# Two transformer layers with expert routing: attention, layer and routing in one planned order per round, with three small jobs moved between engines

**Trace summary.** How to read it: one execution, slowest core, us unless ns; L and a number is a source line. 1 busy time by engine, 2 the same in 40 slices (tenths; PEclk the granted TensorE clock), 3 DMA queues, 4 the chain that set the end, 5 groups by cost and what they waited for, 6 DMA issues and landing times. The chain is left out here.

```text
span 2232.8 us, 33185 instructions
## 1 busy us (share of the span) xinstructions
PE 1900.6 (85%) x11444; PEld 1154.7 (52%) x11444; DVE 1153.0 (52%) x2778; ACT 877.1 (39%) x1727; POOL 541.6 (24%) x607
## 2 busy tenths in 40 slices
PE   4988699999768999987799998879972999999990
PEld 2556443556644345665334566634451666666660
DVE  3656586566758666595766649676730000000004
ACT  1444245555422665542155554315641222222212
POOL 3203220213321022151111206121035233333220
PEclk8899799999878999998799999879985999999995
DMA  5600222440112416010340621034014233333215
GB/s 163 80 2 1 65 35 35 57 60 3 38 36 42 58 25 82 13 38 21 58 58 2 85 34 39 1 57 58 2 35 138 56 71 70 70 67 69 61 19 160
DMA packets 88054, 115.12 MB, mean 52 GB/s; under 512 B 15200, under 2 KB 61216, under 8 KB 87728
## 3 DMA queue, kind: packets, MB, share of 16 engines
q1 hardware_dynamic: 73040, 96.07, 21.5%
q0 software_dynamic: 14848, 16.85, 4.6%
HBM read 40.72 MB, written 21.38 MB: 28 GB/s over the span
## 5 line engine op out<-in xcount | busy, mean ns | idle before, releaser
L523 ACT ACTIVATE b_probs<-b_psum 128x512 f32<-128x512 f32 (+3 forms) x896 | 425.7, 541 | 277.4 <-PE b_psum L482 267.9
L610 DVE TENSOR_REDUCE b_mneg<-b_psum 128x2 f32<-128x384 f32 (+5 forms) x608 | 339.1, 594 | 195.5 <-PE b_psum L461 190.7
L461 PE MATMUL b_psum<-b_qk 96*128 96x192 bf16 (+4 forms) x1280 | 323.3, 326 | 15.1 <-DMA b_qk<-b_split 10.4
L482 PE MATMUL b_psum<-b_qk 99*128 99x192 bf16 (+5 forms) x1344 | 292.6, 289 | 5.2 <-ACT b_probs L523 2.9
L639 POOL TENSOR_TENSOR b_rot<-b_product 128x128 f32<-128x128 f32 x256 | 110.7, 462 | 689.1 <-DVE b_product L590 583.6
L1510 DVE TENSOR_TENSOR b_ye<-b_psum,b_b2b 128x512 f32<-128x512 f32 x32 | 22.1, 692 | 428.5 <-PE b_psum L1465 428.5
L493 PE MATMUL b_psum<-b_probs,b_v 128*32 128x192 f32 (+5 forms) x2688 | 230.3, 422 | 0.0
L1465 PE MATMUL b_psum<-b_w,b_hid 128*128 128x256 f32 x1024 | 222.4, 379 | 0.8 <-ACT b_hid L1489 0.8
L1456 PE MATMUL b_psum<-b_xgt,b_w 128*128 128x512 f32 x512 | 221.2, 592 | 0.0
L1489 ACT ACTIVATE b_hid<-b_psum,b_b 128x512 f32<-128x512 f32 x128 | 88.0, 687 | 317.4 <-PE b_psum L1456 317.4
L428 PE MATMUL b_psum<-b_wqkv,b_xt 128*128 128x384 f32 x512 | 199.1, 525 | 14.6 <-issue 10.2
(11 more groups left out here) (212 smaller groups left out, 2555.2 us busy)
## 6 DMA issues: line engine op xcount, KB each, us to landing
b_qk<-b_split SPq DMA_DIRECT2D x324, 128.0 KB, 5.7
b_w<-in_W SPq DMA_DIRECT2D x16, 1024.0 KB, 7.7
b_qk<-b_split SPq DMA_DIRECT2D x120, 64.0 KB, 2.5
b_src<-in_x SPq DMA_DIRECT2D x4, 1024.0 KB, 5.8
before_last_norm<-b_x SPq DMA_DIRECT2D x4, 1024.0 KB, 4.5
normed<-b_qk SPq DMA_DIRECT2D x4, 1024.0 KB, 4.4
b_rows<-before_last_norm SPq DMA_DIRECT2D x8, 512.0 KB, 7.7
out<-b_rows SPq DMA_DIRECT2D x8, 512.0 KB, 3.0
```

Source lines behind the costliest of these rows:

```text
L461: ins = pe.matmul(out[:, i, :], q[0:KS, h, P * t:P * t + P], q[0:KS, HG + h, a:e], start=not last, stop=True, skip_group_check=True)
L482: ins = pe.matmul(out[:, i, :], q[0:KM, HG + h, P * t:P * t + P], q[0:KM, h, a:e], start=not first, stop=True, skip_group_check=True)
L523: act.activation(probs_of((g, h2, t))[:, heads[0]:heads[-1] + 1, a - BANK * h2:e - BANK * h2], bank, ACT.Exp, scale=SCALE).then_inc(s.exp_ ...
L610: dve.tensor_reduce(out, in_bank(("max",) + x[1:], heads, e - a), AX.X, ALU.max, negate=True).then_inc(s.max_read, 1)
```

**Old kernel.**

| | before |
|---|---|
| time, median of three runs | 2237.52 us |
| profiled execution: time, span | 2234.63 us, 2232.8 us |
| mean granted clock of TensorE | 0.91 of full speed |
| TensorE busy | 1900.6 us (85%) |
| VectorE busy | 1153.0 us (52%) |
| ScalarE busy | 877.1 us (39%) |
| GpSimd busy | 541.6 us (24%) |

**Computes.**

```python
x = ln(x + window_attention(x))        # rotary, each query sees 64 keys        ("near")
x = ln(x + sigmoid(xr @ W_r.T) * (relu(xk @ W_k.T)**2 @ W_v.T))  # xr, xk: mixes of x and the token before
x = ln(x + linear_attention(x))        # elu features, k^T v, no softmax
# last block
h = layernorm(x); x4 = x + causal_attention(h) @ Wproj           # rotary, all earlier keys ("far")
flat = layernorm(x4); gates = softmax(flat @ Wgate); top 2 of 8 experts
pos = cumsum over tokens of the choices; kept while pos < 1024   # routing
x = ln(x4 + sum of gate * expert(flat))                          # W1, gelu, W2 per expert
```

**Change tried.**

- `Between` is gone. Its steps join those of `Plan`, on the five banks (0, 1, 2, 3, 7). A round is now two far groups of a batch, four near groups of the next batch with its two layers, and the other two far groups; the routing of the batch before that stands in the same order. The kernel runs: near groups and layers of batch 0; one round without routing; two rounds with routing; the far groups of the last batch with the routing of the one before; the last routing alone.
- After each round a block of its own clears all semaphores.
- The layer has its own buffers (`xa`, `early`, `am`, ...) in place of parts of the attention's, so three fills of rows with ones go; some of them are smaller, and the two halves of the mixes share a buffer. The exponentials have three slots of one bank in place of four, the values four groups in place of six. The third batch state `x3` goes to DRAM and comes back.
- The key-side causal mask is no longer a product: GpSimd zeroes the upper part of the diagonal block after the exponential (`clear`).
- GpSimd, not VectorE, makes the three bfloat16 parts of the row maxima (`parts`).
- ScalarE, not VectorE, copies the values out of PSUM (`store`).
- The planner takes other landing times for transfers (9.0 us for a load, 2.2 for the maxima rows; 3.0 for all before).

```diff
-    LANDING = 3.0
+    LANDING = {"load": 9.0, "spread": 2.2, "source": 3.0, "x3_in": 3.0, "x3_out": 3.0, "x4_out": 3.0, "z_out": 3.0}
...
-                add(("rotate", j, t), "DVE", 0.98, ("proj", j, t), name("add", *divmod(n - 2, NT)) if n >= 2 else None,
-                    name("values", 2 * j - 5, 1, NT - 1) if j >= 3 else None)
+                add(("rotate", j, t), "DVE", 0.69, ("proj", j, t), name("add", *divmod(n - 2, NT)) if n >= 2 else None)
+                add(("store", j, t), "ACT", 0.34, ("rotate", j, t), name("values", 2 * j - 3, 1, NT - 1) if j >= 2 else None)
...
-            add(("parts", g, h), "DVE", 1.1, name("reduce", g, 4 * h + 3, self.pieces(g, *self.key_spans(g, 4 * h + 3)[-1])[-1]),
+            last = name("reduce", g, 4 * h + 3, self.pieces(g, *self.key_spans(g, 4 * h + 3)[-1])[-1])
+            if h and not windowed[g]:
+                add(("least", g, h), "DVE", 0.28, last)
+                last = ("least", g, h)
+            add(("parts", g, h), "POOL", 1.6, last,
...
+                clear = self.diagonal((g, h, t))
+                if clear:
+                    add(("clear", g, h, t), "POOL", 0.75, ("power", g, h, t, x))
...
-                    elif first:
-                        pe.matmul(out[:, :, 0:P], u.id16[:, :],
-                                  u.causal_k[:, :].unsqueeze(1).broadcast_to([P, len(heads), P]), start=True, stop=True,
-                                  skip_group_check=True)
...
+                if x[0] == "clear":
+                    _, g, h2, t = x
+                    a, e = [c[1:] for c in plan.query_cells(g, h2) if c[0] == t][0]
+                    pool.wait_ge(s.exp_done, order[("power", g, h2, t, plan.pieces(g, a, e)[-1])] + 1)
+                    block = probs_of(x[1:])[:, :, a - BANK * h2:a - BANK * h2 + P]
+                    pool.affine_select(out=block, in_=block, pattern=[[0, HG], [1, P]], compare_op=ALU.is_ge, fill=none,
+                                       base=0, channel_multiplier=-1).then_inc(s.cleared, 1)
...
-            attention(nc, u, att, mid, (True,) * NG, later)
-            between(nc, None, u, mid, att, slots_gathered, slots_dram, z_dram, x4_dram, layer=True)
-            with nc.Fori(0, B - 1) as b:
-                attention(nc, u, att, mid, (False,) * NG + (True,) * NG, later, a["x"][bass.ds(b + 1, 1), :, :])
-                between(nc, b, u, mid, att, slots_gathered, slots_dram, z_dram, x4_dram, layer=True)
-            attention(nc, u, att, mid, (False,) * NG, later)
-            between(nc, B - 1, u, mid, att, slots_gathered, slots_dram, z_dram, x4_dram, layer=False)
+            near, far = (True,) * NG, (False,) * (NG // 2)
+
+            def attend(windowed, ahead=None, route=None, later=None):
+                next_x = a["x"][bass.ds(ahead, 1), :, :] if ahead is not None and later is None else None
+                attend_and_pass_on(nc, u, rounds, windowed, ahead, next_x, route, later, slots_gathered, slots_dram, z_dram, x4_dram)
+                clear(nc, rounds)
+            attend(near, 0, later=later)
+            attend(far + near + far, 1)
+            with nc.Fori(1, B - 1) as b:
+                attend(far + near + far, b + 1, b - 1)
+            attend(far + far, None, B - 2)
+            attend((), None, B - 1)
```

More of the change, by code:

```diff
@@ L45 @@
 KM = KS + 3
+RING = 3
+CELLS = 3
 WQ = P + WINDOW
@@ L202, in __init__ @@
         self.groups = len(windowed)
         self.units = [(g, h) for g in range(self.groups) for h in range(2)]
+        self.of_kind = {True: [g for g in range(self.groups) if windowed[g]],
+                        False: [g for g in range(self.groups) if not windowed[g]]}
         self.begin()
-        self.describe()
-        self.arrange()
+        if route:
+            self.describe_route()
+        if windowed:
+            self.describe()
+        if any(windowed):
+            self.describe_layer()
@@ L208, in query_cells, with place_of, count_shared @@
+        self.arrange()
+        self.count_shared()
+    def place_of(self, g):
+        return self.of_kind[self.windowed[g]].index(g)
+    def count_shared(self):
+        for xs in self.program.values():
+            told = {}
+            for x in xs:
+                if x[0] in LAYER_KINDS:
+                    name = SIGNAL.get(x[0], x[0])
+                    self.order[x] = told.get(name, 0)
+                    told[name] = self.order[x] + 1
     def query_cells(self, g, h):
@@ L325, in describe, with describe_norm @@
                     softmax(n - 1, h)
[L326 to L329, removed]
+            if n in (2, 4) and n + 2 < groups:
+                prep(n // 2 + 1)
+    def describe_norm(self, name, after, applied):
+        for h in range(2):
+            self.add((name + "_var", h), "DVE", 0.8, (after, 2 * h + 1))
+            self.add((name + "_root", h), "ACT", 0.5, (name + "_var", h))
+            self.add((name + "_scale", h), "DVE", 1.1, (name + "_root", h))
+            for out in applied:
+                for t in range(4 * h, 4 * h + 2):
+                    read = (("x3_act", t), ("x3_dve", t + 2)) if out == "h" else (("x4", 2 * h + 1),) * 2 if out == "z" else ((), ())
+                    self.add((out + "_act", t), "ACT", 0.58, (name + "_scale", h), read[0] or None)
+                    self.add((out + "_dve", t + 2), "DVE", 0.41, (name + "_scale", h), read[1] or None)
@@ L331, in last_piece, with diagonal @@
+    def diagonal(self, cell):
+        g, h, t = cell
+        return not self.windowed[g] and P * t >= BANK * h
     def last_piece(self, g, h):
@@ L352, in attention @@
     rows_sent = (s.m_rows0, s.m_rows1)
-    all_projected = NT * (groups // 2)
+    projected = {w: NT * (plan.of_kind[w][-1] // 2 + 1) if plan.of_kind[w] else 0 for w in (True, False)}
     def o_of(g):
@@ L386, in load_done, with done, bank_of, bank_pair @@
                 eng.wait_ge(loaded[groups + n], 16 * 2 * SLOTS)
+    def done(eng, *x):
+        plan.done(eng, s, *x)
+    def bank_of(*x):
+        return u.psum[:, plan.bank[x], :]
+    def bank_pair(*x):
+        return bank_of(*x).rearrange("p (t d) -> p t d", t=2)
+    def half(h):
+        return slice(BANK * h, BANK * h + BANK)
+    def four(h):
+        return slice(4 * h, 4 * h + 4)
+    def product(pe, out, lhs, rhs, k):
+        for t in range(2):
+            for c in range(NC):
+                ins = pe.matmul(out[:, D * t:D * t + D], lhs[:, c, P * (2 * k + t):P * (2 * k + t + 1)], rhs[:, c, :],
+                                start=(c == 0), stop=(c == NC - 1))
+        return ins
+    def turned(pe, out, src, h, c):
+        for t in range(4):
+            ins = pe.transpose(out[:, P * t:P * t + P], src[:, 4 * h + t, P * c:P * c + P], u.id32[:, :])
+        return ins
+    def by_features(pe, out, weights, x, h, c):
+        for a in range(NC):
+            ins = pe.matmul(out, weights[:, a, P * c:P * c + P], x[:, a, half(h)], start=(a == 0), stop=(a == NC - 1))
+        return ins
+    norm_of = {"z": 1, "n1": 0, "n2": 0, "n3": 0}
+    stats_of = {"z": "oc_y", "n1": "y1", "n2": "stats2", "n3": "y3"}
+    which = {"z": ("z", 0), "x1": ("n1", 0), "x2": ("n2", 0), "x3": ("n3", 0), "h": ("n3", 1)}
+    places = {"z": (u.y, u.y), "x1": (u.src, u.src), "x2": (u.src, u.src), "x3": (u.src, u.x3), "h": (u.src, u.src)}
+    def norm_step(x):
+        return x[0].split("_")[0], x[1]
+    def both(name):
+        return 2 if name == "n3" else 1
+    sem = s._asdict()
+    xa = u.xa[:, :, 1:T + 1]
     with nc.Block() as block:
@@ L423, in _ @@
+                g = x[1]
+                n = order[x]
+                q = u.qk[g % RING]
                 if kind == "proj":
                     t = x[2]
-                    if 2 * g == NG and t == 0:
+                    near = windowed[2 * g]
+                    first = 2 * (plan.place_of(2 * g) // 2)
+                    if near and next_x is not None and t == 0 and not first:
                         pe.wait_ge(s.fetched, 4)
+                    x_rows = u.xa[:, :, 1:T + 1] if near else u.xt
@@ L561, in _ @@
         def _(dve):
[L562 to L579, removed]
@@ L616, in _ @@
                     dve.wait_ge(s.out_ready, n + 1)
+                    if route is not None and not windowed[g] and not plan.place_of(g):
+                        dve.wait_ge(s.z_out, 16)
+                        done(dve, "z_turn", 1, 1)
+                        done(dve, "x4", 3)
+                    if route is not None and windowed[g] and not plan.place_of(g):
+                        dve.wait_ge(s.x4_out, 16)
                     if n:
@@ L628, in _, with parts_of_maxima @@
         def _(pool):
-            zero(pool, over)
-            for x in plan.program["POOL"]:
-                n = order[x]
-                if x[0] == "add":
+            link = dve_chain(pool, s.chain)
+            def parts_of_maxima(n, g, h):
+                if h and not windowed[g]:
+                    pool.wait_ge(s.least_done, order[("least", g, h)] + 1)
```

(32 more changed lines are left out.)

1264 lines of the change are left out of this document (604 added, 660 removed), and 6 rows, old and new, of the table SIGNAL.

**Effect.** Faster: a run takes 2.3% less time than it did.

The changed kernel takes 2188.54 us (median of eight runs, 2183.36 to 2192.09), the kernel before, run beside it, 2237.85 us (median of eight, 2235.66 to 2245.87). The ratio is 0.9772, with a 95% interval of 0.9757 to 0.9786: 49 us faster, where 132 us were forecast.

The account below looks back on a forecast made before the run. TensorE was taken to pace the attention but not the round ends. Filling these (153 us) and moving the mask (28) gave 181 us; less 10 a round and 20 for clearing, about 131: 2106, rounded to 2105 us, range 2015 to 2210.

Parts of the forecast that it names:

- TensorE had room at the ends of rounds: From 975 to 1100 us around a round's end, TensorE is busy 88 of 125 us, about 71 us of full-clock work.
- Packed at the steady share, 71 us of work take 74, so a round can save 51 us: Round-end work put into the attention's order at its dense-stretch TensorE share; 51 us a round, 153 us in three rounds.
- the mask product on the key side: Attention's key-side mask moved from TensorE to GpSimd; 16 groups with 32 blocks at 0.06 us give some 28 us.
- are worth little: Maxima's parts and value copies leave VectorE, which does not end the attention; GpSimd and ScalarE have room; no size given.
- what was taken back: Against 181 us of gains: 10 us a round for openings only partly filled by routing, 20 us for clearing counters.
- The slower way that was named: One planned order with five PSUM banks instead of eight loses some 25 us in each of three rounds; slower 0.14.

**Why the prediction was right in direction and wrong in size.**

The main cause of the measured outcome: the layers now run beside two far-attention groups, and without that no gain is left; but in the same joint order a new hole opens in the near-attention groups, about as long as the one that was filled. Both sides were run. With the last two far groups placed behind the layers again and all else as changed, the kernel took 2239.15 us, 51 us more than the changed kernel's 2188.54 and level with the kernel before (2238.07 beside it). With the values of the later groups copied to a side tile, so that preparing them no longer waited for the far groups' values, it took 2144.22 us, 44 us less, and the attention of the third round shrank from 202.1 to 181.3 us.

**Right: TensorE had room at the ends of rounds, and the layers could fill it.** The forecast saw 88 of 125 us busy around a round's end at a clock of 0.66 to 1.00. The layers with two far groups now take 123.9 us at clock 1.00, 96% busy, where the layers and the routing alone had taken 105.0 us at clock 0.92, 82% busy.

**The step that failed: "Packed at the steady share, 71 us of work take 74, so a round can save 51 us".** It took the dense far-attention share for all the work around a round's end, as if the hole there closed and no other opened. Measured as the forecast did it, by TensorE's busy time weighted by the clock (an estimate), the third round had 67 us without work before and 63 after. The hole at the layers went from 26 to 5 us. The opening of the round, which lay in the same 125 us, kept its own (31 and 30 us). The four near groups went from 97.2 to 139.2 us: about half of that is work that moved there, the other half is a hole that grew from 3 to 24 us. Net of all, the three joint rounds (each with far groups, near groups and layers in one order) became 61 us shorter, not 153, and 38.6 of the 61 come from the one that no longer carries a routing.

The change leaves the values four slots where they had six, and the forecast drew nothing from that. With four slots the third pair of groups, near ones, can only be projected, split and loaded when the first pair, far ones, has been multiplied; the loads then come in a stretch with little else to do (98% DMA share from 1150 to 1175 us, TensorE 15.0 of 25 us busy). Two runs on the two links of this chain: moving only 64 of 1,024 columns in these loads gave 31 us, letting the preparation run earlier gave 44 us. No run has both, so whether they add is open. The second gave 6.5 us in the joint round without routing and 18.3 and 18.6 in the two with it: the slots cost most where a routing stands in the same order, and how the two act together was not tried.

**Mis-sized: the mask product on the key side, forecast 28 us, measured 3.** The forecast's own sum is 31 us (512 blocks at 0.06). With the product put back on TensorE and GpSimd's zeroing left out the kernel took 2191.78 us, and the 3 us are within the spread of the runs. TensorE was busy 11 us longer with the products. In a dense part of the last far groups, at clock 1.00 in both, 90 blocks that should make 5.4 us cost 1.1 (79.8 and 78.7 us). So a TensorE that the profile shows busy for 24 of 25 us had room: products recorded with 0.38 us start 0.22 us apart, so their records overlap. The run exchanges two ways of masking. That the zeroing costs about as much as the products is not excluded, though no wait in the trace ends with it. The Trainium skill, "Trainium Kernel Development and Optimization" (Best Practices), says not to judge the distance to the limit (roofline) by the matmul busy share, and "Perfetto Trace Analysis" (Identifying the Most-Contended Engine) gives as the reason that pipelined TensorE instructions look smaller in the trace. The trace agrees that the share misleads, though here it shows too much and not too little: 97% busy in the last 139 us of far attention, and 31 us of products (512 blocks of 0.06 us) cost 3. What such a stretch does wait for was not tried.

**Wrong: the moved maxima's parts and value copies "are worth little".** With both on VectorE again, planned anew, the kernel took 2236.43 us, 48 us more. Some 38 of these lie in the first block (near groups and layers of the first batch) and the first joint round, which carry no routing. VectorE is not the busiest engine, but the parts of the maxima (58.8 us of it) stand in the chain from row maxima to exponential, and the copies (32.6 us) hold the bank of a projection. The waits of TensorE for the maxima's rows grew from 31.6 to 47.8 us. Not all of the 48 us is VectorE's working time: in the first block all engines once stand idle for 6.8 us until such rows arrive. How much comes from the newly planned order, and which of the two jobs counts, stays open.

**Too small: what was taken back.** The forecast set aside 20 us for blocks that only clear counters; that was an allowance without a row. In the changed kernel all engines stand idle at six block boundaries for 5.8, 5.8, 10.9, 6.7, 5.7 and 6.4 us, 41 us in all, against 4.3 and 4.2 us at two boundaries of the kernel before. The third round's opening got 5 us longer, as its boundary is 10.9 us instead of 4.2; beyond the boundary it is no longer than before, though it now holds half a routing. The last routing up to the reading of the experts' slots became 16 us longer (62.2 to 78.6 us) with the same work in it, 12 of them at two such boundaries.

**The slower way that was named** (an order fixed on planned times makes engines wait for late steps, 2310 us) was half there: the near groups lose that way, but the layers' gain is larger.

The gains do not add up by single undoing: without the layers' place 51 us are lost, without the moved jobs 48 and without the mask's move 3, which makes 102. The lost slots take back 44, which leaves 58, and 49 were measured. Each of these runs has its own order.

**What to carry to other kernels.**

When work is packed into one order, ask of every buffer that was made smaller to make room which later preparation now waits for its release: the hole closed at one place opens where the next stage's loads start. A busy share near 1 on TensorE doesn't price a removed product; a stretch of the same work with and without it, at the same clock, does. When two stretches are compared, ask first whether the same work still stands in them. A small job on an engine that is not the busiest can still lie in the chain that feeds the busiest.

**What the hardware showed that was not expected.**

A second queue gave nothing: with ScalarE, not SyncE, issuing the transfers of the maxima's rows the kernel took 2187.67 us against 2188.54, and TensorE's waits for them were 29.1 us against 31.6. The Trainium skill, "DMA: Bandwidth & Descriptors" (Issuing engines are not separate DMA queues), says that transfers run on the same 16 DMA engines whichever engine starts them, and that issuing from several only saves time on the sequencer. This run agrees with it (0.9 us of difference), though it doesn't show what the transfers shared.

GpSimd's zeroing of a diagonal block (128x512 float32) took 650 ns a piece and 82.3 us in all, and no wait in the trace ends with it. With the zeroing and without the products the kernel took 2188.54 us, the other way round 2191.78, a difference within the spread of the runs.
